# Few-column matrices as the stationary operand on 32-column tiles, normalised rows on ScalarE, and a new order of work

### What does this kernel compute?

```python
mod = (_silu(c) @ wmod).reshape(16, 6, 1, -1)          # wmod: 256 x 1536
sa, ca, ga, sb, cb, gb = (mod[:, k] for k in range(6))
ga = (2 * (ga >= 0) - 1) * jnp.maximum(jnp.abs(ga), 0.25)   # gb likewise
h = _layernorm(x) * (1 + ca) + sa
x = x + ga * attention(h)
h = _layernorm(x) * (1 + cb) + sb
x = x + gb * ffn(h)
# attention: 16 query heads, 4 key/value heads, semantic and rotary halves of 32;
# the keys and values of rows 0..127 are pooled to 2 blocks of 64 rows, rows
# 128..255 stay single; softmax over those 130 keys; output times Wo
# ffn: softmax router over 128 experts, top 4, their mixing weights over K = 8
# basis functions silu(x Wgate) * (x Wup), w_down, and a shared expert
```

### What was edited?

Modulations of the attention, pooled keys and pooled values: the few columns become the stationary operand on a tile of 32 columns, the weights or keys stream through it, up to four such tiles stand side by side in the array, and the rows that result are copied out and transposed back. `modulation_rows` goes from two column tiles of 512 columns to four of 256. `hp` is padded with zeros to 32 columns, and the gates are stored to DRAM in two pieces. `f_scaled` moves from VectorE to ScalarE as `rs * x + (-mean * rs)`; its bias is made by one more small operation on VectorE and one on GpSimd, with a column per tile in place of one shared column. The order of calls is new on every engine.

```diff
 def modulation_attention():
-    modulation(wmod0, FM, ((0, D), (1, D + P), (2, 0), (3, P)))
-        # per place: pe.matmul(o, w[:, h, col:col + P], condT[:, h, 0:B], ...)
+    for h in range(2):
+        for j, col in enumerate((D, D + P, 0, P)):
+            ins = pe.matmul(ps[32 * j:32 * j + 32, FM, M_MR:M_MR + P], condT[:, h, :], wmod0[:, h, col:col + P], ...)
+    ins.then_inc(S["mod0_ps"], 1)
+def modulation_attention_T():
+    pe.wait_ge(S["mod0_rows"], 1)                   # copied out by VectorE
+    pe.transpose(ps[:, FM, M_MT:M_MT + P], mod0_rows[:], ident).then_inc(S["mod_ps"], 1)
 def modulation_rows():
-        for c, first in ((0, 512), (32, 0)):
-            ins = pe.matmul(ps[c:c + 32, A2, :], condT[:, h, :], wmod1[:, h, first:first + 512],
+        for j, col in enumerate((512, 768, 0, 256)):
+            ins = pe.matmul(ps[32 * j:32 * j + 32, A2, 0:256], condT[:, h, :], wmod1[:, h, col:col + 256],
 def modulation_T():
-    for k in range(4):
-        ins = pe.transpose(ps[:, FR, c:c + 32], mod_rows[0:32, P * k:P * k + P], ident[0:32, 0:32])
+    for h in range(2):
+        ins = pe.transpose(ps[:, FR, c:c + 64], mod_rows[0:64, P * h:P * h + P], ident[0:64, 0:64])
 def pool_columns(b):
     for t in range(2):
-        ins = pe.matmul(ps[:, FM, c:c + NP], krot[:, 2 * b, 2 * t:2 * t + 2, :], tab[:, C_POOL:C_POOL + NP],
+        ins = pe.matmul(ps[c:c + 32, FM, M_KR:M_KR + P], tab[:, C_POOL:C_POOL + 32], krot[:, 2 * b, 2 * t:2 * t + 2, :],
+def pooled_keys_T():                                # krows: copied out by ScalarE
+    pe.transpose(ps[:, FM, M_KT:M_KT + P], krows[:], ident).then_inc(S["kp_ps"], 1)
 def pool_values():
-            ins = pe.matmul(ps[:, FM, c:c + 3 * B], wkv_f[:, h, KC + P * t:KC + P * t + P], hp[:, h]...)
+            ins = pe.matmul(ps[32 * t:32 * t + 32, AO, M_VR:M_VR + P], hp[:, h, :], wkv_f[:, h, KC + P * t:KC + P * t + P], ...)
+def pooled_values_T():                              # vrows: copied out by ScalarE
+    pe.transpose(ps[:, AO, M_VT:M_VT + 64], vrows[:], ident[0:64, 0:64]).then_inc(S["vp_ps"], 1)
...
 def ln2(i):                                         # GpSimd
-    gp.tensor_tensor(rs2[:], veps[:], mhalf[:, 0:1], ALU.pow).then_inc(S["f_rs"], 1)
+    gp.tensor_tensor(rs2[:, c], veps[:, c], mhalf[:, 0:1], ALU.pow).then_inc(S["f_rs"], 1)
+    gp.tensor_tensor(nmean[:, c], neg[:, c], rs2[:, c], ALU.mult).then_inc(S["f_nmean"], 1)
-def f_scaled(i):                                    # VectorE
-    ve.tensor_scalar(xh2[:], x[:, ORDER[i], :], mv[:, 0:1], rs2[:, 0:1], ALU.subtract, ALU.mult)
+def f_scaled(i):                                    # ScalarE
+    act.activation(xh2[:], x[:, ORDER[i], :], ACT.Identity, bias=nmean[:, i:i + 1], scale=rs2[:, i:i + 1])
...
 # TensorE's order, first half of the attention
-project_kv(2) project_q(0) pool_columns(1) modulation_rows() pool_values() query_127() keys_T(0)
-queries_T(0) query_127_T() turn_back() pooled_value_rows() project_kv(3) scores(0, 0) scores(0, 1)
-modulation_T() score_difference() project_q(1) scores(0, 2) scores(0, 3)
+project_kv(2) pool_columns(0) to_features(3) project_q(0) pool_values() pool_columns(1) project_kv(3)
+pooled_keys_T() pooled_values_T() modulation_rows() query_127() queries_T(0) query_127_T() keys_T(0)
+turn_back() modulation_T() pooled_value_rows() scores(0, 0) score_difference() scores(0, 1)
+project_q(1) scores(0, 2) pooled_T(0, 0) scores(0, 3)
...
 # ScalarE's order: high_gu(1), high_gu(2) leave the exponentials of sequence 0
-keys_and_values(3) high_gu(1) pooled_values(1) exps(0, 0) exps_127() exps(0, 1..3) high_gu(2) semantic_q(1)
+exps(0, 0..3) exps_127() pooled_values(1) semantic_q(1)
 # GpSimd's order
-pooled_value_columns() low_gu(0) even_rows() low_gu(1) ... ln2(0) low_wo(0) ln2(1) low_gu(2)
+even_rows() pooled_value_columns() low_gu(0) low_wo(0) ... ln2(0) low_wo(1) low_gu(1) ln2(1) low_gu(2)
```

More of the change, by code:

```diff
@@ L137, in build @@
         modT = sb("modT", [P, 4, 2, B])
-        mod_rows = sb("mod_rows", [64, 512])
-        gate_rows = slice(32, 32 + B)
+        mod0_rows = sb("mod0_rows", [P, P])
+        mod_rows = sb("mod_rows", [P, 256])
+        gate_rows = slice(64, P)
+        krows = sb("krows", [P, P])
+        vrows = sb("vrows", [64, P])
         gates = sb("gates", [P, B, 2, D])
@@ L192, in build @@
         fbst = sb("fbst", [P, 6])
-        mv = sb("mv", [P, 2])
-        veps = sb("veps", [P, 1])
-        rs2 = sb("rs2", [P, 1])
+        mv = sb("mv", [P, NT, 2])
+        veps = sb("veps", [P, NT])
+        rs2 = sb("rs2", [P, NT])
+        neg = sb("neg", [P, NT])
+        nmean = sb("nmean", [P, NT])
         xh2 = sb("xh2", [P, D])
@@ L273, in _ @@
             sp.wait_ge(S["gate_values"], 1)
-            sp.dma_start(gates_dram, mod_rows[gate_rows, :]).then_inc(S["gates_st"], 16)
-            sp.wait_ge(S["gates_st"], 16)
+            for a in range(2):
+                sp.dma_start(gates_dram[:, D * a:D * a + D], mod_rows[64 + 32 * a:64 + 32 * a + B, :]).then_inc(S["gates_st"], 16)
+            sp.wait_ge(S["gates_st"], 32)
             for b in range(B):
@@ L429, in _ @@
             ln2(0)
-            low_wo(0)
+            low_wo(1)
+            low_gu(1)
             ln2(1)
             low_gu(2)
+            normalise(1, 0)
             low_gu(3)
-            low_wo(1)
             low_gu(4)
-            normalise(1, 0)
+            normalise(1, 1)
+            mix_sum(0, 2)
             ln2(2)
-            mix_sum(0, 2)
-            normalise(1, 1)
             mix_sum(0, 3)
             mix_sum(0, 4)
+            low(S["wd_hi"], 1, wd_l[:], wd_f[:], wd_h[:], S["wd_lo"])
+            ln2(3)
             mix_sum(1, 2)
             mix_sum(1, 3)
-            low(S["wd_hi"], 1, wd_l[:], wd_f[:], wd_h[:], S["wd_lo"])
-            ln2(3)
             mix_sum(1, 4)
             mix_sum(2, 2)
-            add_ffn(0)
             mix_sum(2, 3)
             mix_sum(2, 4)
-            add_ffn(1)
+            add_ffn(0)
             mix_sum(3, 2)
             mix_sum(3, 3)
+            add_ffn(1)
             add_ffn(2)
@@ L478, in to_features @@
                 ins.then_inc(S["hT_ps"], 1)
[L480 to L486, removed]
             def modulation_attention():
@@ L533, in pool_columns @@
                 for t in range(2):
-                    c = M_KP + NP * (2 * t + b)
-                    ins = pe.matmul(ps[:, FM, c:c + NP], krot[:, 2 * b, 2 * t:2 * t + 2, :], tab[:, C_POOL:C_POOL + NP],
+                    c = 32 * (2 * b + t)
+                    ins = pe.matmul(ps[c:c + 32, FM, M_KR:M_KR + P], tab[:, C_POOL:C_POOL + 32], krot[:, 2 * b, 2 * t:2 * t + 2, :],
                                     start=True, stop=True)
-                ins.then_inc(S["kp_ps"], 1)
+                ins.then_inc(S["kr_ps"], 1)
+            def pooled_keys_T():
+                pe.wait_ge(S["kr_out"], 1)
+                pe.transpose(ps[:, FM, M_KT:M_KT + P], krows[:], ident).then_inc(S["kp_ps"], 1)
             def pool_values():
                 pe.wait_ge(S["hp_ready"], 1)
[L542 to L547, removed]
+                for h in range(2):
+                    for t in range(2):
+                        ins = pe.matmul(ps[32 * t:32 * t + 32, AO, M_VR:M_VR + P], hp[:, h, :],
+                                        wkv_f[:, h, KC + P * t:KC + P * t + P], start=h == 0, stop=h == 1)
+                ins.then_inc(S["vr_ps"], 1)
+            def pooled_values_T():
+                pe.wait_ge(S["vr_out"], 1)
+                pe.transpose(ps[:, AO, M_VT:M_VT + 64], vrows[:], ident[0:64, 0:64]).then_inc(S["vp_ps"], 1)
             def pooled_value_rows():
@@ L861, in _ @@
             spread_rows(0)
-            values(0, 0)
             keys_T(1)
             probs_T(0, 1, 0)
+            values(0, 0)
             scores(1, 0)
-            f_features(0)
             probs_T(0, 1, 1)
             spread_rows(1)
+            f_features(0)
+            scores(1, 1)
+            values(0, 1)
             f_logits(0)
-            scores(1, 1)
+            scores(1, 2)
             f_chunk(0, 0)
+            f_chunk(0, 1)
+            project_out(0, 0)
             f_coefT(0)
-            values(0, 1)
+            scores(1, 3)
@@ L874, in _ @@
+            project_out(0, 1)
             f_weights(0)
-            f_chunk(0, 1)
-            scores(1, 2)
+            pooled_T(1, 0)
+            probs_T(1, 0, 0)
+            f_chunk(0, 2)
             f_features(1)
-            f_chunk(0, 2)
             f_chunk(0, 3)
+            probs_T(1, 0, 1)
             f_logits(1)
-            scores(1, 3)
-            project_out(0, 0)
-            project_out(0, 1)
             f_chunk(0, 4)
-            probs_T(1, 0, 0)
-            pooled_T(1, 0)
+            probs_T(1, 1, 0)
@@ L887, in _ @@
+            values(1, 0)
+            pooled_T(1, 1)
+            probs_T(1, 1, 1)
             f_chunk(1, 0)
-            probs_T(1, 0, 1)
+            f_features(2)
+            f_coefT(1)
             f_chunk(1, 1)
```

(189 more changed lines are left out.)

141 lines of the change are left out of this document (75 added, 66 removed).

### What did one profiled run look like?

How to read it: one execution, slowest core, us unless ns; L and a number is a source line. 1 busy time by engine, 2 the same in 40 slices (tenths; PEclk the granted TensorE clock), 3 DMA queues, 4 the chain that set the end, 5 groups by cost and what they waited for, 6 DMA issues and landing times.

```text
span 110.1 us, 1854 instructions; the slowest of 8 cores (107.6 to 110.1 us)
## 1 busy us (share of the span) xinstructions
PE 98.5 (89%) x567; PEld 68.7 (62%) x567; DVE 75.9 (69%) x244; ACT 57.2 (52%) x185; POOL 56.4 (51%) x82
## 2 busy tenths in 40 slices
PE   5969899999699976947899999999999999999870
PEld 2337656446465545525657798858968888888650
DVE  0254638649993495796998583967877968979942
ACT  4101525256889789935787761928534027333210
POOL 4031200048969969691199994089653065362220
PEclk9999589999999999999999999999999999999999
DMA  2989999999952300000000000000000000101011
GB/s 43 160 268 341 260 255 240 322 376 247 297 236 72 121 0 0 0 6 0 0 3 0 0 6 0 0 0 3 0 9 0 0 0 0 48 0 48 0 48 48
DMA packets 4013, 9.51 MB, mean 86 GB/s; under 512 B 418, under 2 KB 2082, under 8 KB 3876
## 3 DMA queue, kind: packets, MB, share of 16 engines
q1 hardware_dynamic: 4004, 9.40, 28.9%
HBM read 8.87 MB, written 0.53 MB: 85 GB/s over the span
## 4 chain that ended last, share of the span: by engine, by line
PE 65%; DVE 14%; DMA 7%; POOL 6%; issue 3%; ACT 2%; SPq 1%; DVEq 0%; ACTq 0%
PE ps L461 11%; PE ps L463 10%; PE ps L462 10%; DMA x<-in_x 7%; PE ps L524 7%; PE ps L622 6%; PE ps L678 4%; PE ps L715 3%; POOL vrep L363 3%; DVE xh L1445 2%; DVE wmod L1493 2%; POOL vpj L328 2%; DVE wmod L1483 2%; PE ps L501 2%; PE ps L719 2%
## 5 line engine op out<-in xcount | busy, mean ns | idle before, releaser
L461 PE MATMUL ps<-wgu_h,fh 128*128 128x512 f32 x40 | 16.8, 420 | 0.0
L463 PE MATMUL ps<-wgu_h,fl 128*128 128x512 f32 x40 | 15.8, 395 | 0.0
L462 PE MATMUL ps<-wgu_l,fh 128*128 128x512 f32 x40 | 15.8, 395 | 0.0
L1086 ACT ACTIVATE wmod<-ps 128x256 f32<-128x256 f32 x20 | 7.7, 385 | 14.2 <-PE ps L463 14.2
L316 POOL TENSOR_TENSOR wgu_l<-wgu_in,wgu_h 128x1024 fp32r<-128x1024 f32 x5 | 11.8, 2375 | 1.0 <-ACT wgu_h L936 1.0
L1000 ACT ACTIVATE probs<-ps,nmax 128x130 f32<-128x130 f32 x32 | 11.5, 372 | 1.2 <-DVE nmax L1391 1.2
L1483 DVE SCALAR_TENSOR_TENSOR wmod<-wmod,ps 128x256 f32<-128x256 f32 x20 | 8.3, 414 | 3.9 <-ACT wmod L1086 3.8
L1493 DVE SCALAR_TENSOR_TENSOR wmod<-wmod,w,ps 128x128 f32<-128x128 f32 x32 | 9.7, 345 | 0.6
L463 PEld LDWEIGHTS ps<-wgu_h,fl 128*128 128x128 f32 x40 | 7.5, 188 | 1.8
L461 PEld LDWEIGHTS ps<-wgu_h,fh 128*128 128x128 f32 x40 | 7.5, 189 | 1.2
L462 PEld LDWEIGHTS ps<-wgu_l,fh 128*128 128x128 f32 x40 | 7.6, 189 | 1.1
(11 more groups left out here) (204 smaller groups left out, 252.2 us busy)
## 6 DMA issues: line engine op xcount, KB each, us to landing
wgu_in<-in_wgu SPq DMA_DIRECT2D x5, 512.0 KB, 18.1
wq<-in_q SPq DMA_DIRECT2D x2, 512.0 KB, 10.7
wmod<-in_mod SPq DMA_DIRECT2D x1, 1024.0 KB, 14.8
wo<-in_wo SPq DMA_DIRECT2D x2, 512.0 KB, 16.3
x<-in_x SPq DMA_DIRECT2D x2, 256.0 KB, 5.6
wmod<-in_mod SPq DMA_DIRECT2D x1, 512.0 KB, 6.1
wkv<-in_kv SPq DMA_DIRECT2D x1, 512.0 KB, 8.5
gates<-gates_rows SPq DMA_DIRECT2D x2, 256.0 KB, 3.3
```

The lines of the kernel that those rows point to most:

```text
L461: pe.matmul(out_, lh, rh, start=start, stop=False)
L462: pe.matmul(out_, lh, rl, start=False, stop=False)
L463: return pe.matmul(out_, ll, rh, start=False, stop=stop)
L1086: act.activation(th[slot(n)], ps[:, CHUNK_BANKS[slot(n)], 0:256], ACT.Tanh, scale=0.5).then_inc(S["th_ready"], 1)
```

### What were the times without the change?

| | before |
|---|---|
| time, median of 2 runs | 112.13 us (112.12 to 112.14) |
| time of the profiled execution | 112.0 us |
| span of the profiled core (slowest of 8) | 110.1 us (the cores: 107.6 to 110.1) |
| busy: TensorE matmul / weight load | 98.5 us (89%) / 68.7 us (62%) |
| busy: VectorE / ScalarE / GpSimd | 75.9 us (69%) / 57.2 us (52%) / 56.4 us (51%) |
| mean granted TensorE clock, by core | 0.972 to 1.000 (profiled core 0.984) |
| chain that ended last, by engine | PE 65%, DVE 14%, DMA 7%, POOL 6%, issue 3%, ACT 2% |

### Faster or slower?

Faster: a run takes 1.5% less time than it did.

| | before | after |
|---|---|---|
| time, median of all runs | 112.1 us (42 runs) | 111.5 us (43 runs) |
| ratio | | 0.985, 95% interval 0.981 to 0.988 |
| profiled core: span, mean clock | 110.1 us, 0.984 | 109.5 us, 0.984 |
| busy PE / DVE / ACT / POOL, us | 98.5 / 75.9 / 57.2 / 56.4 | 97.4 / 73.7 / 59.8 / 55.6 |

By the ratio the change makes the kernel 1.5% faster, 1.7 us; by the medians of all runs it is 0.6 us, or 0.5%. The two differ because a ratio counts only runs close to the quickest of their kernel and none in which the cores of one die ran disturbed (three of the kernel before, at 120 us and more), which leaves the 8 quickest (109.1 to 110.5 us) of the 44 listed runs of the changed kernel, though none of the 44 was disturbed. So 1.5% is the gain of the quicker executions, and the spans of single cores are the better guide to what each part is worth.

The account below looks back on a forecast made before the run. TensorE was taken as busy without a gap from 55 us, so only its idle time and small work before that could be won: 112.1 - 1.5 - 1.5 + 0.3 = 109.4 us, range 107.3 to 111.8 us.

Parts of the forecast that it names:

- faster by over 2%: Whole kernel: the case that the change gains more than 2% in time, chance 0.57; within 2% had 0.37, slower 0.06.
- the two parts that it counts: Second layer norm's pass on ScalarE, and TensorE's small products ahead of the feed-forward stage: 1.5 us won from each.
- The layer norm, forecast at 1.5 us: First tile's second layer norm: with the pass on ScalarE, 1.5 us of TensorE's 1.8 us idle time is won.
- together about 1.5 us, all on the chain: TensorE's late modulations, pooled values, pooled keys and transposes: about 1.5 us saved, all of it on the chain.
- they may take back 0.3 us: Extra copies on ScalarE and VectorE, before the exponentials: they may cost 0.3 us of the gain.
- the late modulations: TensorE's modulation product ahead of the feed-forward stage: 1.84 us falls to about 0.9 us if four column tiles run together.
- the pooled values: TensorE's product ahead of the feed-forward stage: 1.00 us falls to about half, with 0.2 us for the transpose.
- I give it nothing: New order of calls: two weight casts, about 1 us each, leave ScalarE's exponentials; not costed in full, counted as no gain.
- The feared way out: Second weight cast late on GpSimd, full from 55 to 65 us: TensorE waits as long as it saved, time 112.5 us.

### Why was the prediction right in its range and wrong in its steps?

The forecast was 109.4 us with a range of 107.3 to 111.8. The ratio of 0.985 on 112.1 us is 110.4 us, and the median of all runs is 111.5 us; both lie in the range and the direction held. The size was 2.7 us against 1.7 by the ratio and 0.6 by the medians, and "faster by over 2%", which was given 0.57, did not come: the interval of the ratio, 0.981 to 0.988, lies within 2%. That the sum came as near as it did is partly luck, for the two parts that it counts gain nothing without the order of calls, which it put at nothing.

A full-clock core below is one whose mean granted clock was 0.995 or more, and its span is the median over such cores; the kernel before took 108.3 us by this measure on two of the three chips used and 108.0 on the third, where the kernels with two moved calls ran.

**The main cause of the gain is the second layer norm's pass on ScalarE, and only because it stands early enough in ScalarE's list.** The pass alone, in the old order and just ahead of the call that needs its transpose, took 109.7 us on full-clock cores against 108.3 before. With two of its four calls moved earlier it took 107.1 against 108.0. With both parts in the old order those two moves turned a ratio of 1.007 (1.001 to 1.014) into 0.978 (0.969 to 0.987). In the changed kernel, with the pass alone put back on VectorE, full-clock cores took 109.5 us in place of 106.4.

**The layer norm, forecast at 1.5 us, was right on the wait and mis-sized.** VectorE's pass took 2.42 us at the first tile and TensorE idled 1.8 us behind it; after the change that wait is gone. The pass costs 0.60 us on ScalarE, not the 0.385 us of the other pass of 128x256 from which it was estimated, and with two calls moved early it is by itself worth 0.9 us on full-clock cores (108.0 to 107.1). Why VectorE's pass was slow was left open; the runs show it. In the kernel before it started at 47.71 us, beside a GpSimd cast of 2.34 us that had started at 47.65 us, and ended with it. The same pass took 0.36 to 2.57 us on VectorE and 0.59 to 0.63 us on ScalarE wherever it was read. VectorE's operations on 8 and 16 columns, 0.17 and 0.24 us in the changed kernel, took 1.52 and 2.33 us once a swap on GpSimd put its casts of 2.35 us beside them, and ended with them; an operation that reads PSUM took 0.17 us beside the same cast. With that swap the kernel took 113.4 us against 111.5 for the changed kernel (medians of all runs). The Trainium skill, "SBUF — State Buffer", section "SBUF: two separate sides", says that a GpSimd operation and a VectorE operation of certain kinds, one with two inputs in SBUF among them, contend for one pair of ports, which the first to start holds for its whole length, and that ScalarE never waits there; the traces agree, with the numbers just given.

**The step that failed on the column tiles is "together about 1.5 us, all on the chain", with "they may take back 0.3 us" for the extra copies.** The work fell as forecast: the late modulations from 1.84 to 1.00 us (0.9 forecast), the pooled values from 1.00 to 0.63 us and a transpose. But with the tiles alone in the old order TensorE worked 1.56 us less between 10 and 33 us and idled for as long more, and the ratio was 1.000. Of that idle time 1.0 us is a new wait for ScalarE's copy of the pooled value rows; what holds the rest is not traced. With the pass well placed the tiles bring 0.6 us (107.1 to 106.5), and in the new order 0.7 us (107.1 to 106.4). The Trainium skill, "TensorE: Matmul & The Clock Gate", section "Part 3: Packing small matmuls — row/col tiling", says that products on distinct column tiles run at once; this trace agrees: 16 instructions of 256 columns on four tiles took 1.00 us, 0.063 us each, where 512 columns on the whole array took 0.46 us, 0.23 per 256.

**The step that failed most is the order, "I give it nothing".** It decides the sign. Without the two parts the new order is 2.9% slower than before; with the pass back on VectorE and the tiles kept, 2.0% slower (an interval of 0.997 to 1.044). Both were run with one set of places for VectorE's pass, so their sizes hold for these places. With both parts the order takes 2.8 us off the full-clock span of the same parts in the old order. What accounts for it is small: it puts ScalarE's pass ahead of other work. In the old order the second tile's bias lay ready for 4.7 us while ScalarE ran casts and exponentials, and TensorE idled 1.5 us there and 1.0 us at the fourth tile; moving those two calls alone gave 2.7 of the 2.8 us (2.4 when each kernel is taken against the one before on its own chip).

**The feared way out did not happen, but two others like it did.** TensorE's wait for the low parts of the second and third chunk, the forecast's way to 112.5 us, is not among its waits. Instead the copy of the pooled key rows stands on ScalarE behind a cast that waits for the load of the output weights, so TensorE idled up to 2.1 us for it, and not at all on three of the eight cores, where the load came early; and TensorE reached `first_rows` 1.5 us ahead of the rows from GpSimd on all cores. Behind that wait 7 of 8 profiled cores fell to 1.2 GHz for a while. A swap of two neighbours on GpSimd took that wait away, but another of 2.7 us came in its place and all cores lost clock, so what the wait alone costs is not shown.

**The clock was no term of the forecast, and the change did not bring its loss.** Over all runs a core that lost clock took 108.0 us against 106.4 for a full-clock core, and the time is that of the slowest core. The kernel before paid nearly as much, 109.4 us against 108.3, on about as large a share of its cores, three of them in the profiled run right behind the wait for VectorE's pass. So of the 1.6 us about 0.5 us is new, an estimate from these medians. With both parts in the old order and two calls moved, the profiled run shows no low clock before the end, and cores under 0.995 took 106.4 us (12 cores). Three of its four runs took 108.6, 109.2 and 109.9 us, where only 2 of the 44 of the changed kernel came as low as 109.9; that it beats the whole change is likely, but the intervals of the ratios (0.969 to 0.987, 0.981 to 0.988) overlap and the two did not run side by side. Most of the new order is then not needed for the gain.

### What carries over to other kernels?

When a pass moves to another engine, count the calls that stand ahead of it in that engine's list, not its duration: here 4.7 us of other work ahead of a 0.6 us pass turned a gain into a small loss, and two moved calls turned it back. Shorter TensorE work gains only until TensorE reaches its next wait, so look for how far behind the other engines are, and what copies the change adds to them, before adding the saving to a sum. Look at every core's clock before a fall is put down to the change: here the kernel before had it too, in other places. Before a GpSimd cast is moved, look at which VectorE operations it will run beside, even very small ones.

### What was not expected of the hardware?

- A VectorE operation on 8 columns took as long as what remained of a GpSimd cast beside it: two of them together 2.33 us, against 0.24 us without.
- ScalarE's pass of 128x256 from one tile of SBUF to another with scale and bias from columns took 0.60 us, one of 128x256 that reads PSUM, with no such column, took 0.386 us, and a cast of 128x256 within SBUF 0.407 us. So in this trace the longer time goes with the scale and bias columns and not with the place of the input.
- The low clock came at the same place on 7 of 8 cores of the changed kernel, behind an idle time of 1.5 us that all 8 had; core 5, which kept 2.4 GHz, had it too. In the kernel before, 3 of 8 cores fell behind an idle time of 1.7 to 1.8 us that all 8 had. What spared the others stays open.
